# The shifted reads of a relative attention move from SyncE's queue to ScalarE's

## The chip, the cores and the metric

The program runs on all 8 cores of one Trainium2 chip. Every core runs the same instructions on its own ordering of the batch and keeps one of the eight batch entries as its output. The metric is the device time in microseconds of the slowest core. Here that is 2697.67 us, the median of 3 runs (2694.72 to 2743.48). A step, below, is one (batch, head) pair of the first attention; there are 8 x 16 = 128 of them.

## The reference, cut to what matters

The model is four attention blocks and four feed-forward blocks, each with a residual and a layer norm. The change touches the first attention only:

```python
pos = _sinusoid_pos_emb(S, D) @ Wp + bp                      # S = 512, 16 heads of 8
content_score = jnp.einsum('bhsp,bhtp->bhst', q + u, k)
pos_score = jnp.einsum('bhsp,htp->bhst', q + v, pos)
pos_score = _relative_shift(pos_score)                       # pad one column, reshape, drop one row
score = (content_score + pos_score) / jnp.sqrt(P)
weights = jax.nn.softmax(score, axis=-1)
out = jnp.einsum('bhst,bhtp->bhsp', weights, val)
```

`_relative_shift` moves each row of the 512 x 512 position scores by another number of columns. The kernel does that by writing the scores to memory in rows of one pitch and reading them back with a pitch that is one element shorter.

## The kernel before, in words

`relative_attention` (from line 762) goes through 128 steps `g`, one for each batch entry and head. A step's scores are 512 x 512 floats, held as four tiles `t` of 128 rows. Each engine has a program of its own, written out by hand as a loop over `i` from -6 to 130 with four slots `t` in each turn; semaphores tie the engines together. What one turn `i` holds on each engine:

- TensorE: `content(i + 1, ...)` (line 981) makes the content scores in one of three PSUM banks, `position(i + 5, t)` (lines 971 and 972) makes the position scores in one of two other banks, `turn` (line 988) transposes the exponentials of step `i` through the same three banks. When `i` is a multiple of four, `values` (line 999) adds sixteen further matmuls for four heads together.
- ScalarE: in each slot `exps(i + 1, t)` (line 1073), which needs the scores of VectorE, and `keep(i + 5, t)` (line 1080), which copies position scores from PSUM into `pc`, one of three buffers. Further activations, called jobs here, come in some turns: one copy of `o_ps` (line 1091) and a logarithm and an exponential (lines 1063, 1067) when `i` is 1 above a multiple of four, and three conversions of q and k (line 1047) when it is 3 above.
- VectorE: in each slot `score(i + 1, t)` (line 1109), which adds the content scores and the shifted position scores `rel`, and `turned` (line 1116), which copies a transposed bank to `et`.
- GpSimd: the masked copies of k (line 906) and the splitting of q and k (lines 890, 899). It issues no DMA.
- SyncE: only DMAs. `write(g)` (line 929) sends `pc` of step `g` to a scratch buffer in memory, in four DMAs of 32 partitions and 272 KB each; it waits until the four `keep` of that step are done (`pc_ready`) and until the read five steps back has landed. `read(g)` (line 935) fetches the shifted scores as one DMA of 1024 KB into `rel[g % 3]`; it waits until the four writes of that step have landed (`out_done`) and until VectorE is done with step `g - 3` (`s_ready`). Both stand in one queue in the order write(0), write(1), read(0), write(2), read(1), ...: `read(g)` is behind `write(g + 1)`.

`pc` of step `g` is made in turn `g - 5` and its scores are used from the start of turn `g - 1`, so from the last `keep` of a step to its first `score` there are three turns. `keep` itself waits (line 1078) until the writes of three steps earlier have landed, as `pc` has three buffers. ScalarE issues ten DMAs before the loop (lines 801 and 803) and none in it.

Of the kernel before, what the change touches and what calls it, by code (L numbers as in the profile page):

```python
# [20 lines left out]
TB = S // P  # L21
# [673 lines left out]
HEADS = B * H  # L695


AHEAD = 5
RINGS = 3
KEPT = 3  # L700
WIN = S + P
SP_AHEAD = 1
QUAD = 32
PARTS = P // QUAD
EXS = 3
# [23 lines left out]
def job_part(i, job):  # L729

    return 0 if i > 0 and job[0] == "q" else 2
# [30 lines left out]
def relative_attention(nc, m, tag, a, scratch, shared_consts):  # L762
# [5 lines left out]
    with nc.cleanup_on_exit():  # L768
# [12 lines left out]
        with nc.cleanup_on_exit():  # L781
# [8 lines left out]
            with nc.Block() as block:  # L790
                @block.sync
                def _(sp):
                    for dst, src in consts:
                        sp.dma_start(dst[:], a[src]).then_inc(loaded, 16)
                    for dst, src in late[:3]:
                        sp.dma_start(dst[:], a[src]).then_inc(rest_loaded, 16)
# [47 lines left out]
        rel = [sb(f"rel{u}", [P, TB, S]) for u in range(RINGS)]  # L844
# [16 lines left out]
        out_done = [sem(f"out_done{u}") for u in range(AHEAD)]  # L861
        rel_ready = [sem(f"rel_ready{u}") for u in range(RINGS)]
        rows = [scratch[u].rearrange("(t p c) -> p t c", p=P, c=WIN) for u in range(AHEAD)]
        slanted = [bass.AP(scratch[u].tensor, P - 1, [[WIN - 1, P], [P * WIN, TB], [1, S]]) for u in range(AHEAD)]
# [6 lines left out]
        with nc.Block() as block:  # L871
# [49 lines left out]
            @block.sync  # L921
            def _(sp):
                def write(g):
                    sp.wait_ge(pc_ready, TB * (g + 1))
                    if g >= AHEAD:
                        sp.wait_ge(rel_ready[(g - AHEAD) % RINGS], 16 * ((g - AHEAD) // RINGS + 1))
                    for n in range(PARTS):
                        part, cols = slice(n * QUAD, (n + 1) * QUAD), slice(P - (n + 1) * QUAD, P - n * QUAD + S)
                        sp.dma_start(rows[g % AHEAD][part, :, cols], pc[g % KEPT][part, :, cols]).then_inc(out_done[g % AHEAD], 16)

                def read(g):
                    sp.wait_ge(out_done[g % AHEAD], PARTS * 16 * (g // AHEAD + 1))
                    if g >= RINGS:
                        sp.wait_ge(s_ready, TB * (g - RINGS + 1))
                    sp.dma_start(rel[g % RINGS][:], slanted[g % AHEAD]).then_inc(rel_ready[g % RINGS], 16)

                sp.wait_ge(zeroed, KEPT + GROUPS + 2)
                for g in range(HEADS + SP_AHEAD):
                    if g < HEADS:
                        write(g)  # L940
                    if g >= SP_AHEAD:
                        read(g - SP_AHEAD)
                for u in range(RINGS):
                    sp.wait_ge(rel_ready[u], 16 * ((HEADS - u + RINGS - 1) // RINGS))

# [95 lines left out]
            @block.scalar  # L1041
            def _(act):
                def full_of(operand, scale, bias, end):
                    n = operand_at[operand]
                    if n >= 2:
                        act.wait_ge(split_ready, n - 1)
                    ins = nc.scalar.activation(full[n % 2][:], m_ps[:], ACT.Identity, bias=bias, scale=scale)  # L1047
                    ins.then_inc(full_ready, 1)
                    if end:
                        act.wait_ge(full_ready, n + 1)  # L1050
                        act.sem_inc(used, 1)

                def shared(job):
                    kind, n = job[0], job_at[job]
                    if kind in ("q", "k", "sum"):
                        act.wait_ge(made, n + 1)
                    if kind == "q":
                        full_of(("qu", *job[1:]), -inv_scale, bqu[:, job[2]:job[2] + 1], False)
                        full_of(("qv", *job[1:]), -inv_scale, bqv[:, job[2]:job[2] + 1], True)
                    elif kind == "k":  # L1060
                        full_of(job, 1.0, bk(job[2]), True)
                    elif kind == "sum":
                        nc.scalar.activation(lnd[:], m_ps[:], ACT.Ln).then_inc(used, 1)
                        act.wait_ge(used, n + 1)
                        if job[1] >= 1:
                            act.wait_ge(on_ready, job[1])
                        nc.scalar.activation(rec[:], lnd[:], ACT.Exp, scale=-1.0).then_inc(rec_ready, 1)

                def exps(g, t):
                    act.wait_ge(s_ready, TB * g + t + 1)  # L1070
                    if t == 0 and g >= EXS:
                        act.wait_ge(t_ready, TB * (g - EXS + 1))
                    nc.scalar.activation(ex[g % EXS][t][:], s[t][:], ACT.Exp, scale=-1.0, bias=ntop[:, g % 2, t:t + 1]).then_inc(ex_ready, 1)  # L1073

                def keep(g, t):
                    act.wait_ge(p_ready, TB * g + t + 1)
                    if t == 0 and g >= KEPT:
                        act.wait_ge(out_done[(g - KEPT) % AHEAD], PARTS * 16 * ((g - KEPT) // AHEAD + 1))
                    first_col = S - P * (t + 1)
                    nc.scalar.activation(pc[g % KEPT][:, t, :], p_ps[t % 2][:, first_col:first_col + WIN], ACT.Copy).then_inc(pc_ready, 1)  # L1080

                act.wait_ge(zeroed, KEPT + GROUPS + 2)
                act.wait_ge(rest_loaded, REST)
                nc.scalar.preload_act_table_set(LN_EXP)
                for i in range(first, last + 1):
                    if i >= MEMBERS + 1 and i % MEMBERS == 1 and i <= HEADS + 1:
                        group = i // MEMBERS - 1
                        act.wait_ge(pv_ready, TB * (group + 1))
                        if group >= 2:
                            act.wait_ge(on_ready, group - 1)  # L1090
                        nc.scalar.activation(osb[group % 2][:], o_ps[:], ACT.Copy).then_inc(osb_ready, 1)
                    for t in range(TB):
                        if 0 <= i + 1 < HEADS:
                            exps(i + 1, t)
                        if i > first and 0 <= i + AHEAD < HEADS:
                            keep(i + AHEAD, t)
                        for job in steps.get(i, ()):
                            if t == job_part(i, job) + 1:
                                shared(job)
# [1314 lines left out]
```

## Time and profile before

| what | value |
|---|---|
| runs, device us | 2743.48, 2694.72, 2697.67 (median 2697.67) |
| profiled execution: its own time / span of its slowest core (core 7) | 2690.92 / 2689.1 us |
| spans of the cores | 2653.5 to 2689.1 us |
| granted TensorE clock, mean of a core | 0.930 to 0.948 |
| busy share of the span: PE, DVE, ACT, POOL | 81%, 71%, 65%, 48% |
| DMAs of the loop, each step: 4 writes of 272 KB, 1 read of 1024 KB | 512 and 128 in all |

Shares are means over the whole span, in which the first attention is roughly the first third; the rows below are read from that stretch. A window row gives the busy time of each engine in a stretch, the granted clock as a share of full speed, the mean busy share of the core's 16 DMA engines, and what they moved. Where an instruction waits for several semaphores, the trace puts the wait down to the one that came last by its records, which is not always the one that counted.

### The profile page before, as it was taken

To read this page: it belongs to the slowest core of one execution; us is meant where nothing else is said; L and a number is where in the kernel's file an instruction comes from. 1 tells how busy PE (TensorE), PEld (TensorE's weight loads), DVE (VectorE), ACT (ScalarE), POOL (GpSimd) and SP (SyncE) were. 2 spreads that over 40 slices of the span, in tenths; PEclk is the share of its full clock that TensorE was granted. 3 is DMA by queue.
4 is the path that set the end of the run, shared out by engine and by line. 5 is a ranking of instruction groups with operands and counts; after the bars stand their busy time and mean duration, and the time that the engine had idled before them with its cause. 6 is when DMAs were issued, how large, how long until landed. Compare 5 with 4: busy or idle time off the path is not lost. (4 is left out here: it accounts for less than half of the span.)

```text
span 2689.1 us, 49998 instructions; the slowest of 8 cores (2653.5 to 2689.1 us)
## 1 busy us (share of the span) xinstructions
PE 2169.0 (81%) x17330; PEld 1273.6 (47%) x17330; DVE 1900.3 (71%) x3191; ACT 1747.9 (65%) x3536; POOL 1296.3 (48%) x849
## 2 busy tenths in 40 slices
PE   3888888988988978677777776997888988898856
PEld 1444444444444434444444443665555646464533
DVE  2677777777777855899999998226675758576642
ACT  3888877887888856567676765325665657465612
POOL 4645544544545205688888887103241524233220
PEclk7999999999999999899999999778999999899966
DMA  4999999999999920202020100402222222223200
GB/s 133 320 313 303 308 282 299 314 291 303 302 307 323 312 86 8 41 6 37 2 41 2 25 2 9 123 1 61 64 74 67 69 74 60 76 50 89 58 1 4
DMA packets 196998, 352.29 MB, mean 131 GB/s; under 512 B 25446, under 2 KB 43756, under 8 KB 194988
## 3 DMA queue, kind: packets, MB, share of 16 engines
q1 hardware_dynamic: 195308, 346.40, 43.4%
q8 instruction: 140, 2.29, 0.4%
q10 hardware_dynamic: 1440, 2.70, 0.3%
q14 instruction: 110, 0.90, 0.1%
HBM read 161.84 MB, written 142.87 MB: 113 GB/s over the span
## 5 line engine op out<-in xcount | busy, mean ns | idle before, releaser
L666 POOL TENSOR_TENSOR l1a_prob<-l1a_ex,l1a_rec 128x1024 f32<-128x1024 f32 x256 | 514.9, 2012 | 84.0 <-ACT l1a_rec L623 84.0
L1109 DVE CUSTOM_DVE_ANT_0 l0a_s<-l0a_ring_psum,l0a_rel 128x512 f32<-128x512 f32 x512 | 350.9, 686 | 236.4 <-PE l0a_ring_psum L981 162.3
L1080 ACT ACTIVATE l0a_pc<-l0a_pps_psum 128x640 f32<-128x640 f32 x512 | 356.4, 697 | 90.3 <-PE l0a_pps_psum L972 87.6
L1073 ACT ACTIVATE l0a_ex<-l0a_s,l0a_ntop 128x512 f32<-128x512 f32 x512 | 368.6, 720 | 64.0 <-DVE l0a_ntop L1109 56.5
L988 PE MATMUL l0a_ring_psum<-model_ident,l0a_ex 128*128 128x128 f32 x2048 | 321.8, 281 | 73.3 <-DVE l0a_ntop L1109 70.6
L615 ACT ACTIVATE l1a_ex<-l1a_s_psum 128x1024 f32<-128x1024 f32 x256 | 262.7, 1027 | 177.8 <-PE l1a_s_psum L530 177.3
L1116 DVE COPY l0a_et<-l0a_ring_psum 128x512 f32<-128x512 f32 x512 | 351.6, 688 | 7.6 <-PE l0a_ring_psum L988 5.5
L580 DVE TENSOR_REDUCE l1a_top<-l1a_s_psum 128x128 bf16<-128x1024 f32 x256 | 311.0, 1215 | 8.1 <-PE l1a_s_psum L523 8.1
L587 DVE TENSOR_REDUCE l1a_total<-l1a_ex 128x128 f32<-128x1024 f32 x256 | 309.5, 1209 | 2.5 <-ACT l1a_ex L615 2.4
L906 POOL TENSOR_SCALAR l0a_own_k<-l0a_kk,l0a_marks 128x512 f16<-128x512 f16 x128 | 199.4, 1564 | 227.5 <-PE l0a_ring_psum L981 227.4
L988 PEld LDWEIGHTS l0a_ring_psum<-model_ident,l0a_ex 128*128 128x128 f32 x2048 | 234.2, 143 | 155.3 <-DVE l0a_ntop L1109 97.8
L530 PE MATMUL l1a_s_psum<-l1a_top,l1a_minus 128*128 128x512 bf16 x512 | 156.6, 388 | 160.7 <-DVE l1a_top L580 160.6
L890 POOL TENSOR_SCALAR l0a_high<-l0a_x,l0a_marks 128x512 f16<-128x512 f32 x96 | 150.1, 1563 | 221.6 <-ACT l0a_x L1047 221.6
L1976 ACT ACTIVATE l2fa_ex<-l2fa_s_psum,l2fa_ntop,l2fa_scq 128x128 f32<-128x128 f32 x384 | 171.6, 458 | 122.0 <-DVE l2fa_ntop L2066 121.9
L981 PE MATMUL l0a_ring_psum<-l0a_own_k,l0a_qu 128*128 128x512 f16 x512 | 200.6, 392 | 7.7 <-DVE l0a_ntop L1109 7.7
L523 PEld LDWEIGHTS l1a_s_psum<-l1a_own_q,l1a_kk 128*128 128x128 f16 x2048 | 137.5, 99 | 69.0 <-issue 8.8
L971 PE MATMUL l0a_pps_psum<-l0a_pos,l0a_qv 128*128 128x128 f16 (+3 forms) x512 | 156.3, 306 | 16.9 <-ACT l0a_pc L1080 13.5
L545 PE MATMUL l1a_o_psum<-l1a_prob,l1a_own_v 128*32 128x128 f32 x4096 | 166.2, 280 | 3.8 <-POOL l1a_prob L666 3.8
L2012 POOL TENSOR_TENSOR l2fa_ksum<-l2fa_cos_partk,l2fa_sin_partk 128x512 f32<-128x512 f32 x48 | 65.0, 1354 | 206.8 <-DVE l2fa_sin_partk L2041 129.3
L523 PE MATMUL l1a_s_psum<-l1a_own_q,l1a_kk 128*128 128x128 f16 x2048 | 158.0, 221 | 7.7 <-DMA l1a_own_q<-l1a_q_lo 7.5
L972 PE MATMUL l0a_pps_psum<-l0a_pos,l0a_qv 128*128 128x512 f16 (+3 forms) x512 | 156.6, 306 | 0.0
L2022 POOL TENSOR_TENSOR l2f_kt<-l2fa_ksum,l2fa_rn 64x512 f32<-64x512 f32 x96 | 124.3, 1295 | 50.4 <-issue 18.8
(340 smaller groups left out, 4170.9 us busy)
## 6 DMA issues: line engine op xcount, KB each, us to landing
scratch<-l0a_pc SPq DMA_DIRECT2D x512, 272.0 KB, 6.1
l0a_rel<-scratch SPq DMA_DIRECT2D x128, 1024.0 KB, 9.5
l2fa_swappedk<-l2fa_rawk SPq DMA_DIRECT2D x192, 64.0 KB, 2.0
l2fa_swappedq<-l2fa_rawq SPq DMA_DIRECT2D x192, 64.0 KB, 2.0
l2f_wqkv<-in_L_ffn_Wqkv SPq DMA_DIRECT2D x6, 1536.0 KB, 7.7
l2f_vev<-l2fa_v SPq DMA_DIRECT2D x48, 128.0 KB, 2.3
l1fw_w<-in_L_ffn_w SPq DMA_DIRECT2D x16, 256.0 KB, 6.0
l2f_wo<-in_L_ffn_Wo SPq DMA_DIRECT2D x6, 512.0 KB, 9.0
```

The source lines that it names most:

```text
L523: last = nc.tensor.matmul(s_ps[n % SLOTS][:, b, :], kk[g % 2][:, ts(b * TB + k, P)], own_q[c][:, ts(b * TB + q, P)], start=(b % HALF == 0) ...
L580: nc.vector.tensor_reduce(top[n % SLOTS][:], s_ps[n % SLOTS][:].rearrange("p b q -> p q b"), AX.X, ALU.max).then_inc(top_ready, 1)
L587: nc.vector.tensor_reduce(total[n % EXS][:], ex[n % EXS][:], AX.X, ALU.add).then_inc(total_ready, 1)
L615: nc.scalar.activation(ex[n % EXS][:], s_ps[n % SLOTS][:].rearrange("p b q -> p q b"), ACT.Exp, scale=inv_scale).then_inc(ex_ready, 1)
L666: nc.gpsimd.tensor_tensor(prob[n % PROBS][:].rearrange("p b q -> p q b"), ex[n % EXS][:], rec[n % EXS][:].rearrange("p (q b) -> p q b", b= ...
L906: nc.gpsimd.tensor_scalar(own_k[g % OWNS][:], kk[j][:], marks[:, 2 + c:3 + c], None, ALU.mult).then_inc(own_k_ready, 1)
L981: nc.tensor.matmul(ring[content_place(TB * g + t) % RING][:], qu[j][:, ts(t, P)], own_k[g % OWNS][:], start=True, stop=True).then_inc(c_re ...
L988: done = nc.tensor.transpose(ring[turn_place(TB * g + k) % RING][:, ts(t, P)], ex[g % EXS][t][:, ts(k, P)], m.ident[:])
L1073: nc.scalar.activation(ex[g % EXS][t][:], s[t][:], ACT.Exp, scale=-1.0, bias=ntop[:, g % 2, t:t + 1]).then_inc(ex_ready, 1)
L1080: nc.scalar.activation(pc[g % KEPT][:, t, :], p_ps[t % 2][:, first_col:first_col + WIN], ACT.Copy).then_inc(pc_ready, 1)
L1109: nc.vector.tensor_tensor_reduce(s[t][:], ring[content_place(TB * g + t) % RING][:], rel[g % RINGS][:, t, :], 1.0, 3.0e38, ALU.add, ALU.mi ...
L1116: nc.vector.tensor_copy(et[g % MEMBERS][k][:], ring[turn_place(TB * g + k) % RING][:]).then_inc(et_ready, 1)
```

## The change

SyncE's loop keeps `write` alone. `read` moves, with the same two waits, into ScalarE's program: in slot 0 of turn `i`, after `exps(i + 1, 0)` and `keep(i + 5, 0)` and ahead of that turn's other slots, ScalarE waits and issues `read(i + 3)`. The number of buffers, the sizes and all arithmetic stay as they are.

```diff
-SP_AHEAD = 1
+READ_AHEAD, READ_AT = 3, 0
...
-                def read(g):
-                    sp.wait_ge(out_done[g % AHEAD], PARTS * 16 * (g // AHEAD + 1))
-                    if g >= RINGS:
-                        sp.wait_ge(s_ready, TB * (g - RINGS + 1))
-                    sp.dma_start(rel[g % RINGS][:], slanted[g % AHEAD]).then_inc(rel_ready[g % RINGS], 16)
-
                 sp.wait_ge(zeroed, KEPT + GROUPS + 2)
-                for g in range(HEADS + SP_AHEAD):
-                    if g < HEADS:
-                        write(g)
-                    if g >= SP_AHEAD:
-                        read(g - SP_AHEAD)
+                for g in range(HEADS):
+                    write(g)
...
+                def read(g):
+                    act.wait_ge(out_done[g % AHEAD], PARTS * 16 * (g // AHEAD + 1))
+                    if g >= RINGS:
+                        act.wait_ge(s_ready, TB * (g - RINGS + 1))
+                    act.dma_start(rel[g % RINGS][:], slanted[g % AHEAD]).then_inc(rel_ready[g % RINGS], 16)
...
                         if i > first and 0 <= i + AHEAD < HEADS:
                             keep(i + AHEAD, t)
+                        if t == READ_AT and 0 <= i + READ_AHEAD < HEADS:
+                            read(i + READ_AHEAD)
```

## Rows read from the trace of the kernel before

**Rows 1.** The page: span, then the DMA engines' share in 40 slices.
```profile
span 2689.1 us, 49998 instructions; the slowest of 8 cores (2653.5 to 2689.1 us)
...
DMA  4999999999999920202020100402222222223200
GB/s 133 320 313 303 308 282 299 314 291 303 302 307 323 312 86 8 41 6 37 2 41 2 25 2 9 123 1 61 64 74 67 69 74 60 76 50 89 58 1 4
```
**Rows 2.** Line 1109, all of it: duration min/median/max, first and last start.
```profile
L1109 DVE CUSTOM_DVE_ANT_0 l0a_s<-l0a_ring_psum,l0a_rel x512: 677/685/693, 62.8 to 967.3; 128x512 f32<-128x512 f32 x171
```
**Rows 3.** Windows: stretch, busy us of PE, PEld, DVE, ACT, POOL, clock, DMA share, GB/s.
```profile
62.80:967.30 904.50, 789.14 (x4800) 417.12 (x4801) 679.09 (x1571) 735.89 (x1188) 432.77 (x302) 0.98 0.96 303
...
509.00:511.00 2.00, 1.97 (x11) 1.03 (x10) 1.86 (x6) 2.00 (x5) 1.56 (x1) 1.00 1.02 385
...
513.00:514.00 1.00, 1.00 (x6) 0.52 (x5) 1.00 (x2) 1.00 (x3) 0.00 (x0) 1.00 0.58 81
...
517.00:519.00 2.00, 0.46 (x3) 0.13 (x2) 0.22 (x1) 1.15 (x2) 0.00 (x0) 1.00 1.06 396
```
**Rows 4.** Timeline of SyncE's queue, 406 to 420 us: start, us, what.
```profile
407.92 0.38 SPq L935 DMA_DIRECT2D l0a_rel<-scratch  x1
411.98 3.42 SPq L929 DMA_DIRECT2D scratch<-l0a_pc  x4
415.50 1.05 SPq L935 DMA_DIRECT2D l0a_rel<-scratch  x1
```
**Rows 5.** Timeline of VectorE: first scores of two steps, and what they waited for.
```profile
418.81 0.69 DVE L1109 CUSTOM_DVE_ANT_0 l0a_s<-l0a_ring_psum,l0a_rel 128x512 f32<-128x512 f32 x1 [1.06 <-DMA l0a_rel<-scratch]
...
426.01 0.69 DVE L1109 CUSTOM_DVE_ANT_0 l0a_s<-l0a_ring_psum,l0a_rel 128x512 f32<-128x512 f32 x1 [1.80 <-PE l0a_ring_psum L981]
```
**Rows 6.** Lines 935 and 929: issue ns min/median/max, then us to landing min/median/max.
```profile
L935 SPq DMA_DIRECT2D l0a_rel<-scratch x128: 376/991/1862, 52.4 to 952.4; - x128
DMA to landing us min/median/max: 6.3/9.5/12.0
...
L929 SPq DMA_DIRECT2D scratch<-l0a_pc x512: 302/645/2537, 45.6 to 944.1; - x171
DMA to landing us min/median/max: 3.6/6.1/11.9
```
**Rows 7.** Timeline of VectorE in a turn with `values`: four scores in a row.
```profile
500.96 0.69 DVE L1109 CUSTOM_DVE_ANT_0 l0a_s<-l0a_ring_psum,l0a_rel 128x512 f32<-128x512 f32 x1 [0.41 <-PE l0a_ring_psum L981]
...
507.04 0.69 DVE L1109 CUSTOM_DVE_ANT_0 l0a_s<-l0a_ring_psum,l0a_rel 128x512 f32<-128x512 f32 x1 [0.62 <-PE l0a_ring_psum L981]
```
**Rows 8.** Timeline of ScalarE: the first and last of eight activations without a gap.
```profile
507.24 0.71 ACT L1073 ACTIVATE l0a_ex<-l0a_s,l0a_ntop 128x512 f32<-128x512 f32 x1
...
511.45 0.72 ACT L1080 ACTIVATE l0a_pc<-l0a_pps_psum 128x640 f32<-128x640 f32 x1
```
**Rows 9.** Waits of SyncE's queue, 62.8 to 960 us: us in total, times, longest.
```profile
SPq L929 <- ACT l0a_pc L1080: 309.5, 124, 5.5
SPq L935 <- DMA scratch<-l0a_pc: 54.1, 41, 4.8
```
**Rows 10.** Line 1066, a wait of ScalarE's sequencer: first and last start.
```profile
L1066 ACTq EVENT_SEMAPHORE  x31: 17/17/17, 138.3 to 977.7; - x31
```
**Rows 11.** Timeline of ScalarE around 138.3 us, in program order.
```profile
138.52 0.72 ACT L1080 ACTIVATE l0a_pc<-l0a_pps_psum 128x640 f32<-128x640 f32 x1
139.11 0.62 ACT L1063 ACTIVATE l0a_lnd<-l0a_om_psum 128x512 f32<-128x512 f32 x1
```
**Rows 12.** Timeline of ScalarE's own DMA issues at the program's start: start, us.
```profile
0.74 0.41 ACTq L801 DMA_DIRECT2D model_xt<-in_x  x1
...
2.14 1.24 ACTq L801 DMA_DIRECT2D model_center_w<-in_center_w  x1
...
6.49 3.04 ACTq L803 DMA_DIRECT2D l0a_wo<-in_L_attn_WoS  x1
```
**Rows 13.** Waits of TensorE, 62.8 to 960 us.
```profile
PE l0a_pps_psum L971 <- ACT l0a_pc L1080: 9.5, 21, 1.0
```

## The prediction

> **What bounds the kernel now.** I read the page first, for where DMA matters: in the slices up to the fourteenth the 16 DMA engines are nine tenths busy or more and move about 300 GB/s, afterwards hardly at all [rows 1]. That stretch is the loop of the first attention: its first score starts at 62.8 us, its last at 967.3 [rows 2], 904.5 us for 511 intervals of a quarter step, 7.08 us a step. The change touches nothing else of the 2689 us, so 2% of the whole (54 us, about what a measurement of this kernel can tell from no change) is 0.42 us a step.
>
> Then the windows, for what is full in that stretch. ScalarE is busy 735.9 of 904.5 us, TensorE 789, VectorE 679, the DMA engines 0.96 [rows 3]. None of these alone is the bound: over a microsecond or two the DMA rate swings between 81 and 396 GB/s around its 303, with the share at 0.58 in the poor one.
>
> Third, the two timelines of SyncE and VectorE side by side. The read issued at 407.92 is used by the score that starts at 418.81, the one issued at 415.50 by the score at 426.01 [rows 4, 5]: 10.9 and 10.5 us from issue to use, where a read takes 9.5 us to land and up to 12.0 [rows 6]. VectorE stood idle for 1.06 and 1.80 us before these. The second wait is put down to TensorE, but the bank it names is filled ahead of time; I read both as waits for the read. So in many steps the read ends the wait. It is late because it queues: four writes went out 3.4 us ahead of the read at 415.50, which could only follow them [rows 4].
>
> Last, the pace without that wait. In a turn with `values` four scores are (507.04 - 500.96) / 3 = 2.03 us apart [rows 7], 8.1 us for the turn, set by TensorE and VectorE handing banks to each other. Elsewhere ScalarE runs without a gap, (511.45 - 507.24) / 7 = 0.60 us an activation [rows 8]. The other three turns of a group of four hold 24 activations of `exps` and `keep` and 6 jobs: 30 x 0.60 = 18.0 us. Together 26.1 us a group, against 4 x 7.08 = 28.3 now.
>
> **The change, part by part.**
>
> *Reads leave SyncE's queue.* The 128 issues of about 1 us leave SyncE. Its writes start no earlier for it: in 124 cases of 128 a write waits for `keep` [rows 9]. SyncE's wait for landing writes (54.1 us, 41 times) goes over to ScalarE. The read no longer stands behind the next step's writes, and the write no longer behind a read in the same queue. Worth: all lateness of reads at most, 28.3 - 26.1 = 2.2 us a group, 70 us over 32 groups. A read is then asked for 1.75 steps ahead, 12.4 us instead of 10.7; with 9.5 us to land I take VectorE's wait as gone, and keep "not at all" as the other end.
>
> *Reads enter ScalarE's program.* 128 issues, 0.38 to 1.86 us each on SyncE [rows 6]; ScalarE's own ten at the start take 0.41 to 3.04, the long ones with others queued [rows 12]. No row shows an issue between activations. What one shows is that ScalarE's sequencer runs ahead: the wait of line 1066 is passed at 138.3 us, although `keep` and the logarithm that stand ahead of it start at 138.52 and 139.11 [rows 10, 11]. It therefore has something like two queued activations, 1.2 us, to hide an issue under. So in itself an issue costs between 0 and about 1.3 us (1.86 less one activation); I take 0, and count the issue, at 0.7 us, only where it follows a late wait (next).
>
> *A wait enters ScalarE's program*, and this decides. `read(i + 3)` needs the writes of `i + 3` landed, whose last `keep` ended turn `i - 2`. Between lie turn `i - 1` and the two activations of slot 0. Queued behind that wait are the other `exps` and `keep` of the turn; behind those, TensorE's `position`, which already waits for `keep` now and then [rows 13], the transposes and the scores. GpSimd and SyncE have nothing there but their ordinary inputs. The shortest gap comes once a group, where turn `i - 1` has no job: 8 + 2 activations, 6.0 us less the 0.1 by which an activation outlasts its slot, 5.9. The next shortest is 11 + 2 activations, 7.8. A step's writes take three issues and the last one's landing: 3 x 0.645 + 6.1 = 8.0 by the medians, 8.7 by the issues of rows 4 [rows 4, 6]; I take 8.3 for now. At the other end stand the quickest landings, 1.9 + 3.6 = 5.5. A write that has no read ahead of it in its queue must come below 8.3, but it shares the same engines with the read, so it stays above 5.5: I take 7.0, the middle. Wait: 7.0 + 0.7 + 0.1 - 5.9 = 1.9 us a group; the gap of 7.8 just holds.
>
> *The rest.* `keep`'s old wait (line 1078) asks for a write that the turn before has already waited for: nothing. The prologue: ScalarE waits for write(0) at about 50 us, when it is ahead of everything else and idle in any case; 0, at worst one write's 8 us, once.
>
> *Sum.* 26.1 + 1.9 = 28.0 us a group against 28.3: -0.3, times 32 about -10 us. Ends: 5.5 us and a 0.4 us issue give no wait, 26.1, -70 us; 8.3 and 1.86 give 4.4, 30.5, +70 us. Against the profiled execution's own 2690.92 that is 2681; it stands 6.75 us under the median of the runs shown, so against 2697.67 I forecast **2688 us**.
>
> **The rivals.**
>
> *The wait costs nothing (faster).* With two queues, writes and reads fill each other's poor stretches, and the writes land inside 5.9 us. For it: the DMA engines reach 385 to 396 GB/s when the stream is steady and fall to 81 in between [rows 3], so there is room. The time is 2698 - 70 = 2628; from a wait below about 0.5 us a group on, it is over 2%. In a sentence of its own: the Trainium skill ("DMA: Bandwidth & Descriptors", section "Queues, rings and completion order") says that a DMA engine goes round robin between the queues that have work for it, which no row here shows, as the loop has one queue only.
>
> *The wait moves from VectorE to ScalarE and grows (slower).* Writes take 8.3 us or more and the issue is held up like the longest here. Place: line 1080's slot 0, once a group. From 4 us of wait a group (writes and issue together above 9.8 us) it is over 2% slower; at 8.3 + 1.86 it is 2698 + 70 = 2768. For it: `keep` loses a whole turn of slack, and ScalarE is the engine that is full in three turns of four. Against: a slower loop also loads the DMA engines less.
>
> *The DMA engines are the bound already.* At a share of 0.96 [rows 3] there are at most 0.04 x 904 = 36 us to win, 2662; at an unchanged 303 GB/s nothing, 2698. I set 2690. By the Trainium skill (same page, section "Issuing engines are not separate DMA queues") DMAs of all issuing engines share the same 16 DMA engines, and issuing from several saves only issue time; by that rule the change wins nothing here, since SyncE's issue time bounds nothing. The trace agrees as far as the share of 0.96 goes, and disagrees in so far as that share holds stretches of 81 GB/s.
>
> **How the numbers follow.** Forecast, a gain eaten mostly by the new wait: 0.40 (its own range 2665 to 2715). DMA engines as the bound: 0.25 (2662 to 2700). Wait free: 0.20. Wait grown: 0.15. Within 2% are the first two, 0.65; faster 0.20; slower 0.15. The range leaves out the outer half of either rival: 2640 to 2745.
>
> **What would show it.** Right: `score` (line 1109) no longer idle ahead of the first slot of a step; ScalarE idle before `exps` of slot 1 about once a group, for some 2 us, with the DMA `scratch` as releaser; the read's issue on ScalarE under 1 us; last score near 957 us. The first rival: ScalarE gapless, a DMA rate above 320 GB/s, last score near 900. The second: ScalarE's wait for `scratch` above 4 us a group. The third: share 0.97 or more at the same GB/s, and landings that grow by what the queues saved. The forecast is wrong from the start if an issue on ScalarE holds back activations that stand behind it even with the writes long landed.

## The result, and the profile after

The change makes the kernel **slower, by a ratio of 1.034 with a 95% interval of 1.029 to 1.038**; the medians of all four runs of each kernel are 2770.1 and 2696.19 us. The forecast was 2688 us with a range of 2640 to 2745; the time lies outside it, on the side of the second rival. Some executions run with one die at a lower clock; the ratios here and below, and the times of the experiments, are taken from the others alone, and where a kernel had too few of these for a ratio, a time stands instead.

The profiled execution took 2769.39 us. Its page, span and DMA slices, against [rows 1]:

```profile
span 2767.6 us, 49950 instructions; the slowest of 8 cores (2735.8 to 2767.6 us)
...
DMA  4999998998899890111111010121232222223200
GB/s 140 295 295 282 294 283 256 283 276 259 271 285 268 278 295 18 26 22 15 26 13 29 9 17 2 45 83 43 50 88 62 72 64 70 68 59 82 51 9 4
```

The first attention now reaches into the fifteenth slice, at a lower rate. The line of the scores (line 1108 here, duration min/median/max, first and last start), against [rows 2], and the window of that stretch, against [rows 3]:

```profile
L1108 DVE CUSTOM_DVE_ANT_0 l0a_s<-l0a_ring_psum,l0a_rel x512: 678/684/693, 62.7 to 1045.7; 128x512 f32<-128x512 f32 x171
```

```profile
62.70:1045.70 983.00, 810.70 (x4809) 434.27 (x4809) 688.14 (x1572) 735.90 (x1193) 443.13 (x305) 0.94 0.92 278
```

983.0 us against 904.5: 78.5 us more, which is the whole difference of the two spans (2767.6 - 2689.1). A step takes 7.69 us for 7.08. ScalarE is busy for the same 735.9 us as before, so it has not got more to do; the DMA engines have fallen from a share of 0.96 and 303 GB/s to 0.92 and 278. The waits say what came in between (us in total, times, longest): first ScalarE's and, in a block of its own, two of them as they were before; then TensorE's, the first against [rows 13], and the second as it was before:

```profile
ACT l0a_ex L1064 <- DMA scratch<-l0a_pc: 136.2, 52, 5.2
ACT l0a_pc L1071 <- PE l0a_pps_psum L963: 61.0, 73, 1.9
ACT l0a_ex L1064 <- DVE l0a_ntop L1108: 19.5, 17, 3.6
```

```profile
ACT l0a_pc L1080 <- PE l0a_pps_psum L972: 81.6, 92, 2.8
ACT l0a_ex L1073 <- DVE l0a_ntop L1109: 54.0, 50, 5.2
```

```profile
PE l0a_pps_psum L962 <- ACT l0a_pc L1071: 92.2, 82, 4.3
PE l0a_om_psum L1003 <- ACTq L1042: 59.6, 28, 5.7
```

```profile
PE l0a_om_psum L1012 <- ACTq L1051: 15.4, 25, 0.6
```

ScalarE stands for 136.2 us ahead of the `exps` of slot 1 until a step's writes have landed. Part of this takes the place of waits that it had before (81.6 and 54.0 us are now 61.0 and 19.5), so its idle time grows by 78.5 us, from 904.5 - 735.9 = 168.6 to 983.0 - 735.9 = 247.1. It hands the delay on: TensorE's `position` waits 92.2 us for `keep`, where it waited 9.5, and its matmuls for the next batch's k wait 59.6 us for ScalarE's conversions of q, where they waited 15.4. One such place in the timeline (start, us, what; SyncE's writes of step 54 first, then ScalarE):

```profile
454.60 3.07 SPq L929 DMA_DIRECT2D scratch<-l0a_pc  x4
...
463.03 0.69 ACT L1071 ACTIVATE l0a_pc<-l0a_pps_psum 128x640 f32<-128x640 f32 x1
464.33 0.37 ACTq L1077 DMA_DIRECT2D l0a_rel<-scratch  x1
464.75 0.72 ACT L1064 ACTIVATE l0a_ex<-l0a_s,l0a_ntop 128x512 f32<-128x512 f32 x1 [1.02 <-DMA scratch<-l0a_pc]
```

The writes go out at 454.60, the read that waits for them at 464.33: 9.7 us for a step's writes to land. The next `exps` would have started at 463.64, behind the `keep` of 463.03; it starts at 464.75, with the issue of 0.37 us in that gap. Last the two lines of DMAs (issue ns min/median/max, then us to landing), against [rows 6]:

```profile
L1077 ACTq DMA_DIRECT2D l0a_rel<-scratch x128: 366/367/437, 52.5 to 1035.3; - x128
DMA to landing us min/median/max: 6.0/8.7/11.4
...
L929 SPq DMA_DIRECT2D scratch<-l0a_pc x512: 302/634/2350, 45.9 to 1027.8; - x171
DMA to landing us min/median/max: 2.7/5.6/12.0
```

An issue on ScalarE takes 0.37 us each time. Reads land a little sooner, and so does a single write DMA (5.6 us for 6.1). The last of a step's four writes does not: in the 50 steps for which the trace has all four landings, it lands 9.7 us (median) after the first is issued, against 9.4 before.

A late wait has a second cost, TensorE's clock. One place, in a turn with the conversions of q and k (ScalarE, then TensorE, then the window):

```profile
495.99 0.37 ACTq L1077 DMA_DIRECT2D l0a_rel<-scratch  x1
496.40 0.72 ACT L1064 ACTIVATE l0a_ex<-l0a_s,l0a_ntop 128x512 f32<-128x512 f32 x1 [3.77 <-DMA scratch<-l0a_pc]
...
498.19 0.69 ACT L1038 ACTIVATE l0a_x<-l0a_om_psum,l0a_bqv 128x512 f32<-128x512 f32 x1
```

```profile
493.62 0.38 PE L972 MATMUL l0a_ring_psum<-l0a_own_k,l0a_qu 128*128 128x512 f16 x1
...
498.97 2.08 PE L1003 MATMUL l0a_om_psum<-model_xt,l0a_wk 128*128 128x512 f32 x2 [4.26 <-ACTq L1042]
500.84 0.63 PE L972 MATMUL l0a_ring_psum<-l0a_own_k,l0a_qu 128*128 128x512 f16 x1
```

```profile
496.90:503.70 6.80, 4.73 (x13) 2.42 (x14) 1.50 (x4) 5.38 (x10) 5.15 (x4) 0.50 0.60 189
```

ScalarE waits 3.77 us for the writes and converts q only then; TensorE stands idle for 4.26 us until it has. From 496.90 to 503.70 its granted clock is 0.50, the lower of its two levels (1.2 GHz), and the same matmul takes 0.63 us for 0.38. In the whole stretch the clock is 0.94 for 0.98 before [rows 3]: some 126 us at 0.50 against 38. As many matmuls (4809 for 4800) keep TensorE busy for 810.7 us, where it was 789.1. How much of the 78.5 us goes through the clock no run separates; it came back wherever the late wait was gone (0.98 to 1.00 from 100 to 900 us, below).

### The profile page after: what moved, and what is told of

Read it like the earlier page. It is cut to its first block and busy times, and to the rows that moved or that the text cites. A ratio compares the mean times of both kernels' runs of the same rounds, so it can differ in the third digit from the quotient of the medians.

```text
span 2767.6 us, 49950 instructions; the slowest of 8 cores (2735.8 to 2767.6 us)
## 1 busy us (share of the span) xinstructions
PE 2175.2 (79%) x17282; PEld 1288.0 (47%) x17330; DVE 1908.6 (69%) x3191; ACT 1740.1 (63%) x3536; POOL 1303.1 (47%) x849
## 5 line engine op out<-in xcount | busy, mean ns | idle before, releaser
L1064 ACT ACTIVATE l0a_ex<-l0a_s,l0a_ntop 128x512 f32<-128x512 f32 x512 | 367.1, 718 | 167.0 <-DMA scratch<-l0a_pc 136.2
L979 PE MATMUL l0a_ring_psum<-model_ident,l0a_ex 128*128 128x128 f32 x2048 | 328.3, 286 | 7.8 <-DVE l0a_ntop L1108 6.4
L979 PEld LDWEIGHTS l0a_ring_psum<-model_ident,l0a_ex 128*128 128x128 f32 x2048 | 251.6, 148 | 70.0 <-issue 19.8
L962 PE MATMUL l0a_pps_psum<-l0a_pos,l0a_qv 128*128 128x128 f16 (+3 forms) x512 | 162.2, 317 | 101.3 <-ACT l0a_pc L1071 97.0
L972 PE MATMUL l0a_ring_psum<-l0a_own_k,l0a_qu 128*128 128x512 f16 x512 | 206.6, 403 | 0.0
```

What stands on the lines that cost most here:

```text
L972: nc.tensor.matmul(ring[content_place(TB * g + t) % RING][:], qu[j][:, ts(t, P)], own_k[g % OWNS][:], start=True, stop=True).then_inc(c_re ...
L979: done = nc.tensor.transpose(ring[turn_place(TB * g + k) % RING][:, ts(t, P)], ex[g % EXS][t][:, ts(k, P)], m.ident[:])
```

## The experiments

The theory at first was A: ScalarE's program stops for the landing of the writes. Its rivals were B, that two queues make the transfers slower, and C, that the issues cost ScalarE its time.

**The wait alone.** The kernel before, reads still on SyncE, with this in ScalarE's slot 0:

```diff
+                        if t == 0 and 0 <= i + 3 < HEADS:
+                            act.wait_ge(out_done[(i + 3) % AHEAD], PARTS * 16 * ((i + 3) // AHEAD + 1))
```

> The kernel before, with one thing of the change: in slot 0 of turn i ScalarE waits until the writes of step i + 3 have landed, and issues nothing; the reads stay in SyncE's queue. Theory A (ScalarE's program stops for the landing of the write, and all that stands behind it in the turn is late): slower by most of the change's 74 us or more, 2740 to 2800 us, with ScalarE waiting over 100 us for the scratch DMAs. Theory B (two queues make the writes and reads slower on the same DMA engines): as before, 2680 to 2710 us. Theory C (the issue itself costs ScalarE its time): as before, 2680 to 2710 us.

Measured: 1.013 of the kernel before (1.005 to 1.022), 2736.84 us. Its waits:

```profile
ACT l0a_ex L1073 <- DMA scratch<-l0a_pc: 78.1, 59, 2.6
```

The wait alone costs time, where B and C wanted none; but it is 78 us of waiting, under the 100 that A wanted, the time lies a little under A's 2740, and it is some two fifths of the loss, not most of it.

**The late wait without its cause.** The changed kernel, its read fetching the buffer of the step before (so the position scores are those of that step):

```diff
-                    act.wait_ge(out_done[g % AHEAD], PARTS * 16 * (g // AHEAD + 1))
+                    old = max(g - 1, 0)
+                    act.wait_ge(out_done[old % AHEAD], PARTS * 16 * (old // AHEAD + 1))
...
-                    act.dma_start(rel[g % RINGS][:], slanted[g % AHEAD]).then_inc(rel_ready[g % RINGS], 16)
+                    act.dma_start(rel[g % RINGS][:], slanted[old % AHEAD]).then_inc(rel_ready[g % RINGS], 16)
```

SyncE's wait for the reuse of a buffer moves by one step with it, and at the end it waits for the last write.

> The changed kernel, but read(g) fetches the scratch buffer of step g - 1, whose writes landed a turn earlier; the position scores are so those of the step before. Place, size, queue and issue of the read are those of the change, only the late wait has lost its cause. Theory A: ScalarE's wait for the scratch DMAs falls below 20 us and the time to 2640 to 2700 us, at or below the kernel before. Theory B: 2750 to 2790 us, since the two queues are still there. Theory C: 2750 to 2790 us, since the 128 issues are still there.

Measured: 2678.28 us in the profiled execution and 2692.83 in one other, against 2688.9 for the kernel before. ScalarE's wait for the writes is down to 2.2 us. The window of the loop's middle, and the landings of the reads, then of the writes:

```profile
100.00:900.00 800.00, 701.67 (x4342) 374.93 (x4338) 606.63 (x1395) 657.23 (x1067) 399.76 (x279) 0.99 0.99 305
```

```profile
L1079 ACTq DMA_DIRECT2D l0a_rel<-scratch x128: 365/367/436, 53.6 to 949.1; - x128
...
DMA to landing us min/median/max: 7.4/11.5/14.6
...
DMA to landing us min/median/max: 2.7/7.9/12.5
```

This is A against B and C: with the late wait gone the loss is gone, though all 128 issues and the second queue remain. TensorE's clock is back at 0.99 too. But nothing is won over the kernel before either, and the rows say why: the DMA engines are at 0.99 and 305 GB/s, and what the queues save in waiting comes back as longer landings, 11.5 us for a read and 7.9 for a write DMA.

**The read a slot later.** `READ_AHEAD, READ_AT = 3, 1`.

> The changed kernel with the read one slot later, in slot 1 of the same turn: the writes get about 1.5 turns to land, the reads 1.5. Theory A: ScalarE's wait for the scratch DMAs falls to a half or less (136 us on the slowest core with slot 0) and the time to 2690 to 2740 us, with VectorE starting to wait for a few reads. Theories B and C: 2750 to 2790 us.

Measured: 1.012 (1.003 to 1.020), 2735.61 us. ScalarE's waits for the writes, in all:

```profile
ACT l0a_ex L1064 <- DMA scratch<-l0a_pc: 76.0, 35, 4.0
ACT l0a_x L1038 <- DMA scratch<-l0a_pc: 20.2, 6, 3.9
ACT l0a_pc L1071 <- DMA scratch<-l0a_pc: 5.6, 2, 3.9
```

101.8 us, where slot 0 has 144.7 counted alike (136.2, and 8.5 ahead of `keep`): not the half or less that A wanted, but the time is in A's range: a quarter turn more for the writes gives back two thirds of the loss.

**One more turn for the writes.** The changed kernel with `AHEAD = 6` for 5, twice, and the kernel before with the same edit.

> The changed kernel with AHEAD = 6 for 5: position scores, keep and writes run one more turn ahead, with one more scratch buffer; the writes get 2.25 turns to land and the reads still 1.75. Theory A: both waits vanish and the loop runs at the pace of ScalarE and TensorE, 6.5 to 6.9 us a step: 2620 to 2680 us, faster than both kernels. Theory B: 2730 to 2790 us. Theory C: 2740 to 2790 us.

> The kernel before with AHEAD = 6: one queue, one more turn for writes and reads to land. Theory E (the DMA engines need some 7.0 us for a step's 2112 KB, however the transfers are queued, and bound the kernel before): 2670 to 2700 us, a share of 0.98 or more at about 305 GB/s, landings longer than before. Rival (the kernel before is bound by the latency of the chain write, read, use): the extra turn frees it, 6.5 to 6.7 us a step, 2620 to 2650 us.

> The changed kernel with AHEAD = 6 once more, for its interval: with no late wait on either side it differs from the kernel before with AHEAD = 6 (0.990 of the kernel before, 312 GB/s) by the queue of the reads and their issue on ScalarE only. Theory F (two queues move a little less than one, 305 for 312 GB/s): 0.995 to 1.003 of the kernel before. Rival (the queues make no difference): 0.985 to 0.993.

Measured: the changed kernel 2683.73 us in the first profiled execution and 0.998 (0.995 to 1.000), 2684.01 us, the second time; the kernel before 0.990 (0.984 to 0.995), 2667.26 us. The windows of the changed kernel, first and second time, then of the kernel before:

```profile
100.00:900.00 800.00, 700.77 (x4323) 376.25 (x4321) 605.50 (x1390) 658.15 (x1068) 402.86 (x281) 0.99 0.99 305
```

```profile
100.00:900.00 800.00, 693.98 (x4266) 371.20 (x4264) 595.22 (x1367) 647.21 (x1051) 398.09 (x278) 0.98 0.98 300
```

```profile
100.00:900.00 800.00, 712.97 (x4438) 382.79 (x4437) 623.06 (x1426) 671.37 (x1091) 405.99 (x284) 0.99 1.00 312
```

A said that both waits vanish (they do: ScalarE's wait for the writes is 1.2 us) and that the loop falls to 6.5 to 6.9 us a step. It does not: 7.07 us (first score 66.7, last 969.9) and 7.15 the second time (66.0 to 979.8), against 6.96 us in the one queue. Here theory E came in, but for a time 3 us under its 2670: the DMA engines bound both kernels, at a share of 0.98 to 1.00 and 300 to 312 GB/s. That the changed kernel then stands behind the one queue by 0.8% is what theory F expected; the two intervals touch, so the size is not settled, nor whether the second queue or ScalarE's part in it makes the difference. Nor was the one queue free of late waits, as F's comparison had it; its `keep` waits for the writes of three steps earlier:

```profile
ACT l0a_pc L1080 <- DMA scratch<-l0a_pc: 38.7, 31, 3.1
```

**Fewer bytes.** Both kernels with the read cut to two of four row blocks; the other blocks of `rel` stay at zero.

```diff
-        slanted = [bass.AP(scratch[u].tensor, P - 1, [[WIN - 1, P], [P * WIN, TB], [1, S]]) for u in range(AHEAD)]
+        slanted = [bass.AP(scratch[u].tensor, P - 1, [[WIN - 1, P], [P * WIN, 2], [1, S]]) for u in range(AHEAD)]
```

> The kernel before, with the read cut to the first two of its four row blocks (512 KB for 1024; the other two blocks of the position scores are left at zero). Theory E: the DMA engines have a quarter less to do, and the loop falls to the pace of ScalarE and TensorE, 6.5 us a step: 2610 to 2645 us. Rival (a chain of latencies of which the size is a small part): 2670 to 2700 us.

> The changed kernel with the same half read. Theory E with A: the writes land sooner as the engines are free sooner, about 7 us, ScalarE's wait for the scratch DMAs falls below 60 us, and the time to 2620 to 2680 us. Rival (the wait is set by something else than the load on the DMA engines): the wait stays above 100 us and the time above 2730 us.

Measured: the kernel before 0.973 (0.968 to 0.979), 2618.27 us; the changed kernel 0.995 (0.992 to 0.997), 2678.07 us. The window of the kernel before, then the wait and the window of the changed one:

```profile
100.00:900.00 800.00, 732.82 (x4623) 394.52 (x4616) 650.45 (x1495) 691.47 (x1129) 407.34 (x284) 1.00 0.88 246
```

```profile
ACT l0a_ex L1064 <- DMA scratch<-l0a_pc: 36.5, 20, 4.4
ACT l0a_pc L1071 <- DMA scratch<-l0a_pc: 5.0, 2, 3.0
```

```profile
100.00:900.00 800.00, 698.24 (x4288) 376.95 (x4289) 602.63 (x1381) 651.23 (x1058) 397.87 (x277) 0.97 0.84 229
```

With a quarter of the bytes gone the kernel before runs at 6.61 us a step (first score 61.2, last 905.2). So the load on the DMA engines bounds it, as E has it. The late wait shrinks with the load as well, ahead of `exps` from 136.2 to 36.5 us, and the time falls into E's range, yet the changed kernel stays 2% behind: a step's writes still take 8.3 us to land (median of 50 steps), and TensorE's clock is 0.97 for 1.00. The trace shows where the 60 us stand: from one first `exps` to the next, the turn with the conversions of q and k takes 9.28 us for 7.58, the other three at most 0.2 us more than without the change.

**The wait and an issue.** The wait-alone kernel with one tiny DMA on ScalarE behind the wait:

```diff
+                            act.dma_start(small[:, i + 3:i + 4], a["bo"]).then_inc(small_ready, 16)
```

> The wait-alone kernel plus, right behind the wait, one DMA of 512 bytes on ScalarE (a constant into a column of its own), so that ScalarE has the change's wait and the change's issue, while the reads stay on SyncE. Theory D (the change is the late wait plus the issue of 0.37 us that follows it, in the 60 to 70 of 100 steps where the wait is late, some 30 us): slower than the wait alone by 20 to 40 us, 2755 to 2785 us, close to the changed kernel. Theory B (what the wait alone leaves of the change's 74 us comes from the second queue's traffic): as the wait alone, 2725 to 2750 us.

Measured: 1.022 (1.014 to 1.030), 2749.63 us, between the wait alone and the whole change, and by its point a little nearer the wait alone. ScalarE's wait and two windows, this kernel's and the wait-alone kernel's:

```profile
ACT l0a_ex L1074 <- DMA scratch<-l0a_pc: 78.1, 41, 3.9
```

```profile
115.00:275.00 160.00, 142.89 (x756) 75.49 (x755) 106.34 (x242) 116.14 (x187) 71.02 (x50) 0.79 0.92 269
```

```profile
115.00:275.00 160.00, 130.57 (x802) 69.34 (x802) 113.48 (x261) 123.42 (x199) 73.34 (x51) 0.99 0.96 284
```

This does not show D. The wait is the same 78.1 us in all, the interval overlaps with the wait alone's (1.005 to 1.022), 2749.63 us lies under D's range and in B's, and the highest of the three executions behind the ratio (2766.15 us, the profiled one) ran at a clock of 0.79 for 160 us, where the wait alone had 0.99. The tiny DMA is also more than an issue: it puts 128 pieces of 4 bytes a step on the DMA engines. So what the change costs beyond the wait alone stays open: the issue behind a late wait, the reads starting only when ScalarE gets to them, or the second queue.

**Half the width.** `pc`, `rel` and `scratch` in 16-bit floats, in the kernel before and in the changed one; the position scores are rounded on their way through memory.

```diff
-        pc = [sb(f"pc{u}", [P, TB, WIN]) for u in range(KEPT)]
-        rel = [sb(f"rel{u}", [P, TB, S]) for u in range(RINGS)]
+        pc = [sb(f"pc{u}", [P, TB, WIN], F16) for u in range(KEPT)]
+        rel = [sb(f"rel{u}", [P, TB, S], F16) for u in range(RINGS)]
...
-    scratch = [nc.dram_tensor(f"scratch{u}", [S * WIN], F32).ap() for u in range(AHEAD)]
+    scratch = [nc.dram_tensor(f"scratch{u}", [S * WIN], F16).ap() for u in range(AHEAD)]
```

> The kernel before with pc, rel and scratch in 16-bit floats: the position scores are rounded on their way, all else is the same; 1056 KB a step in as many packets, each half as long. Theory E (bytes on the DMA engines bound the kernel before): the loop runs at the pace of ScalarE and TensorE, 6.5 to 6.7 us a step, 2600 to 2630 us, faster than both kernels. Rival (the number of packets, not bytes, sets the DMA engines' time): 2670 to 2700 us.

> The changed kernel with pc, rel and scratch in 16-bit floats (the position scores are rounded on their way). Theory G (the wait is late because the DMA engines have nearly a full step of work, so that a step's writes cannot land in the 1.25 turns): at half the bytes the writes land in about 5 us, ScalarE's wait for the scratch DMAs falls below 10 us, and the time is that of the kernel before in 16-bit floats, 0.970 to 0.977 of the kernel before. Rival (the issue on ScalarE or the second queue costs by itself): 0.98 or more.

Measured: the kernel before 0.972 (0.969 to 0.976), 2609.06 us, faster than both kernels; the changed one 0.975 (0.969 to 0.981), 2617.02 us. The window of the former, and the one wait for the writes that ScalarE has in the latter:

```profile
100.00:900.00 800.00, 732.55 (x4620) 397.68 (x4619) 654.62 (x1504) 692.10 (x1130) 404.37 (x281) 1.00 0.68 162
```

```profile
ACT l0a_ex L1064 <- DMA scratch<-l0a_pc: 1.2, 1, 1.2
```

A write DMA now lands in 3.0 us for 6.1 in the kernel before, and in the changed one the last of a step's writes lands 5.8 us after the first issue (median of 50 steps). The wait is late once, by 1.2 us, and the change costs nothing measurable. So G came in: the place of the wait is only as bad as the load on the DMA engines makes it. The packets are as many as before, so their number was not the bound.

## Why the prediction was wrong

*The step that failed* is the size of the new wait: "I take 7.0, the middle". A step's writes take 9.7 us, not 7.0, and ScalarE's wait came to 136.2 / 32 = 4.3 us a group where the sum had 1.9. The measured sizes in the same term give 9.7 + 0.37 + 0.1 - 5.9 = 4.3, and with it the sum gives 26.1 + 4.3 = 30.4 us a group; the loop took 4 x 7.69 = 30.8. The error was to set the middle between a loaded and an idle landing for a loop whose DMA engines stood at a share of 0.96. The upper end was low too: median issue and median landing of four DMAs are not the time of the last of the four, which was 9.4 us in the kernel before, not 8.3. So "A write that has no read ahead of it in its queue must come below 8.3" failed as well: taking the reads out of the queue brought a step's writes in no sooner.

*"Once a group"* was wrong with it. At 9.7 us the gap of 7.8 us no longer holds: 52 late waits by the records, not 32, with 10 to 15 of them in each of the four turns of a group. Most of the lost time does fall where the prediction put it: from one first `exps` to the next, the turn with the conversions of q and k, which follows one without a job, grew from 7.96 to 9.64 us (means), and the next largest growth is from 6.10 to 6.90. The prediction named `position`, the transposes and the scores as what stands behind the wait; TensorE's wait for the conversions of q, and the clock that TensorE loses by standing idle, are terms that the sum did not have.

*What the reads' leaving is worth*, 2.2 us a group at most, was right as a distance to the pace of the engines: with the load gone the loop runs at 838.4 us for 127.75 steps, 6.56 us, 26.2 us a group, for the 26.1 of the sum. That it is met so closely is partly luck: the turn with `values` takes 7.7 us there and the other three 18.9, where the sum had 8.1 and 18.0. It was wrong as a gain within reach. With no late wait on ScalarE the loop of the older-data kernel still took 7.05 us a step (64.0 to 964.4), since the DMA engines were full. The third rival had said this, with the sign by which it would be known: a share of 0.97 or more at the same GB/s, and landings that grow by what the queues saved. In the changed kernel itself the sign did not show (0.92 and 278 GB/s), as the late wait slows the loop first; it showed as soon as that wait was gone. The rival had a chance of 0.25; what it names is why the orders of the queues that were tried stayed within about 1% of the kernel before at best.

*The second rival* was right in place, sign and mechanism, with a chance of 0.15: writes of 8.3 us or more and a wait above 4 us a group. That its 2768 us is so near the 2770.1 is luck: its writes of 8.3 us were too short and its issue of 1.86 us too long (9.7 and 0.37), and "once a group" failed here too. What spoke against it in the prediction, that a slower loop loads the DMA engines less, showed only as a fall from 0.96 to 0.92.

*Right:* an issue on ScalarE costs nothing while its sequencer runs ahead. The read at 455.32 is issued before the `exps` at 455.62 and the `keep` at 456.24 that stand ahead of it in the program:

```profile
455.32 0.41 ACTq L1077 DMA_DIRECT2D l0a_rel<-scratch  x1
455.62 0.71 ACT L1064 ACTIVATE l0a_ex<-l0a_s,l0a_ntop 128x512 f32<-128x512 f32 x1
...
456.24 0.68 ACT L1071 ACTIVATE l0a_pc<-l0a_pps_psum 128x640 f32<-128x640 f32 x1
```

*Right:* the reads were late and are so no more in most steps. Before, the reads of [rows 4] land 0.12 us ahead of the scores at 418.81 and 426.01, as the prediction read it, and 71 of 120 steps have the read land less than 0.25 us ahead of its first score; after, 19 have. The read at 455.32 is used by the score at 469.87, 14.5 us later. VectorE still waits there, but for TensorE, which waits for ScalarE:

```profile
469.87 0.69 DVE L1108 CUSTOM_DVE_ANT_0 l0a_s<-l0a_ring_psum,l0a_rel 128x512 f32<-128x512 f32 x1 [1.00 <-PE l0a_ring_psum L972]
```

*Two queues for one* brought no rate: at full load two queues moved 300 to 305 GB/s and one 312. The Trainium skill ("DMA: Bandwidth & Descriptors", section "Issuing engines are not separate DMA queues") says that issuing from several engines saves only issue time; these rates agree with it.

## What to carry to other kernels

Before a wait for a DMA is put into the program of an engine that is full, ask how late that landing can be at the load that the DMA engines have, and take the landing of the last DMA from rows at that load, not a middle towards an idle queue. A wait in SyncE's queue holds up DMAs alone; the same wait in ScalarE's program here stopped every activation behind it and then TensorE, whose clock fell to 0.50 while it stood. And where the DMA engines show 0.96 in a stretch, count their bytes first: halving the width of the position scores on their way through memory gave 0.972, more than any order of the queues tried here (0.990 at best), at the price of rounding them.

## What the runs showed that was not expected

A DMA issue took 0.37 us on ScalarE's queue of reads every time (366 to 437 ns), against 0.38 to 1.86 on SyncE's mixed queue. One queue of mixed writes and reads with rows of about 2 KB went no higher than 312 GB/s a core over 800 us, at a share of 1.00 with all eight cores running. With rows half as long the share fell to 0.68 only, for 162 GB/s, so a byte cost about a third more engine time (0.68 / 162 against 1.00 / 312). In the changed kernel with its two queues the same 162 GB/s came at a share of 0.60:

```profile
100.00:900.00 800.00, 732.09 (x4623) 396.51 (x4621) 654.60 (x1506) 693.00 (x1132) 404.14 (x281) 1.00 0.60 162
```
